# Experts' products as plain fp32 matmuls instead of three float32r matmuls on split operands

### What is the reference?

```python
def _L1_ffn_ref(x, gate_w, w1, w2):
    n, t, d = x.shape                      # 2, 2048, 256
    e = gate_w.shape[0]                    # 8 experts, hidden width 1024
    k = int(EXPERT_CAPACITY * t / e)       # 512
    scores = jnp.einsum('ntd,ed->nte', x, gate_w)
    probs = jax.nn.softmax(scores, axis=-1)
    g, m = jax.lax.top_k(probs.transpose(0, 2, 1), k)
    batch_idx = jnp.arange(n)[:, None, None]
    xin = x[batch_idx, m]
    h = jnp.einsum('nekd,edf->nekf', xin, w1)
    h = jax.nn.gelu(h, approximate=False)
    h = jnp.einsum('nekf,efd->nekd', h, w2)
    out_tok = g[..., None] * h
    out = jnp.zeros((n, t, d), dtype=x.dtype).at[batch_idx, m].add(out_tok)
    return out
```

### What was edited?

The masking, the remainders and the copies of the masked parts go, with their buffers and semaphores. The products read the fp32 tiles hg, h1 and w directly, one matmul call per chunk in place of three. The weights of two experts lie in two fp32 slots that the DMA fills; a slot is refilled when the second list of its expert has done its "down" products. The hidden tile h1 now holds all eight blocks in place of four, and "down" waits for its blocks one by one instead of for all eight parts.

```diff
-        w_in = sb("w_in", [P, 2, DC * F])
-        w_up = sb("w_up", [P, 2, 2, DC * F], F32R)
-        w_rest = sb("w_rest", [P, 2, 2, DC * F], F32R)
+        w = sb("w", [P, 2, 2, DC * F])
...
-                load(0)
-                with sp.Fori(1, E) as e:
-                    sp.wait_ge(sem("w_split"), e * WQ)
-                    load(e)
+                load(0, 0)
+                load(1, 1)
+                with sp.Fori(1, ITEMS) as i:
+                    for slot in range(2):
+                        sp.wait_ge(sem("down_mm"), i * 4 * SL + (2 * slot + 2) * SL)
+                        load(i * 2 + slot, slot)
...
-                with dve.Fori(0, LOOKS - WQ) as i:
-                    look(i, None)
-                dve.wait_ge(sem("w_in"), 32)
-                with dve.Fori(LOOKS - WQ, LOOKS) as i:
-                    look(i, i - (LOOKS - WQ))
+                with dve.Fori(0, LOOKS) as i:
+                    look(i)
...
-                def split(whole, rest, done, count, slot):
-                    to = masked[:, slot, :]
-                    if not (isinstance(count, int) and count <= 4):
-                        dve.wait_ge(sem("upper"), count - 4)
-                    dve.tensor_scalar(to.bitcast(I32), whole.bitcast(I32), UPPER, None, ALU.bitwise_and)\
-                        .then_inc(sem("masked"), 1)
-                    dve.wait_ge(sem("masked"), count)
-                    dve.tensor_tensor(rest, whole, to, ALU.subtract).then_inc(sem(done), 1)
...
-                            act.wait_ge(sem("h1_split"), i * 4 * FT + n * FT + f - 3)
-                            act.activation(h1[:, f % 4, :], ph[:, f % 2, :], ACT.Gelu).then_inc(sem("gelu"), 1)
-                            if f > 0:
-                                put(h1_up[:, f - 1, :], splits(i, n, ahead) + f, ring(n, f - 1))
-                        put(h1_up[:, FT - 1, :], splits(i, n, ahead) + FT, ring(n, FT - 1))
+                            act.activation(h1[:, f, :], ph[:, f % 2, :], ACT.Gelu).then_inc(sem("gelu"), 1)
...
-                        pe.wait_ge(sem("hg_split"), (i * 4 + n + 1) * DC)
+                        pe.wait_ge(sem("hg"), (i * 4 + n + 1) * DC)
                         if b == 0:
-                            pe.wait_ge(sem("w_split"), (i - 1) * 2 * WQ + (e2 + 1) * WQ)
-                        pe.wait_ge(sem("upper"), splits(i, n, ahead))
+                            pe.wait_ge(sem(f"w_in{e2}"), i * 32)
                         for f in range(FT):
                             pe.wait_ge(sem("gelu"), i * 4 * FT + n * FT + f - 1)
-                            m = in_parts(ph[:, f % 2, :], DC, lambda c, part: part(w_up, w_rest)[
-                                :, e2, 0, c * F + f * P:c * F + (f + 1) * P],
-                                lambda c, part: part(hg_up, hg_rest)[:, c, :])
+                            for c in range(DC):
+                                m = pe.matmul(ph[:, f % 2, :], w[:, e2, 0, c * F + f * P:c * F + (f + 1) * P],
+                                              hg[:, c, :], start=(c == 0), stop=(c == DC - 1))
                             m.then_inc(sem("up_mm"), 1)
...
-                        pe.wait_ge(sem("h1_split"), i * 4 * FT + (n + 1) * FT)
-                        pe.wait_ge(sem("upper"), splits(i, n, ahead) + FT)
                         for s in range(SL):
                             pe.wait_ge(sem("scaled"), i * 4 * SL + n * SL + s - 1)
-                            m = in_parts(po[:, s % 2, 0:D], FT,
-                                         lambda f, part: part(h1_up, h1_rest)[:, f, s * P:(s + 1) * P],
-                                         lambda f, part: part(w_up, w_rest)[:, e2, 1, f * D:(f + 1) * D])
+                            for f in range(FT):
+                                if s == 0:
+                                    pe.wait_ge(sem("gelu"), i * 4 * FT + n * FT + f + 1)
+                                m = pe.matmul(po[:, s % 2, 0:D], h1[:, f, s * P:(s + 1) * P],
+                                              w[:, e2, 1, f * D:(f + 1) * D], start=(f == 0), stop=(f == FT - 1))
                             m.then_inc(sem("down_mm"), 1)
```

More of the change, by code:

```diff
@@ L10 @@
 I32 = mybir.dt.int32
-F32R = mybir.dt.float32r
 ALU = mybir.AluOpType
@@ L39 @@
 FT = F // P
-UPPER = -4096
 BITS = 30
@@ L81 @@
 PER_BLOCK.update({f"kq_in{slot}": DS // SLOTS * 16 for slot in range(SLOTS)})
-PER_TURN = dict(gt_mm=4 * DC, hg=4 * DC, hg_split=4 * DC, up_mm=4 * FT, gelu=4 * FT, h1_split=4 * FT,
-                down_mm=4 * SL, scaled=4 * SL)
+PER_TURN = dict(gt_mm=4 * DC, hg=4 * DC, up_mm=4 * FT, gelu=4 * FT, down_mm=4 * SL, scaled=4 * SL)
 def shape_constants():
@@ L1362, in experts @@
         PARTS = 5
-        WQ = 2 * DC * F // K
         samelist = sb("samelist", [P, P])
@@ L1393, in experts @@
         ids = sb("ids", [P, NL * SL], U32)
-        w_in = sb("w_in", [P, 2, DC * F])
-        w_up = sb("w_up", [P, 2, 2, DC * F], F32R)
-        w_rest = sb("w_rest", [P, 2, 2, DC * F], F32R)
+        w = sb("w", [P, 2, 2, DC * F])
         xg = sb("xg", [P, 2, SL, D])
         hg = sb("hg", [P, DC, K])
[L1400 to L1405, removed]
+        h1 = sb("h1", [P, FT, K])
         ys = sb("ys", [P, 2, SL, D])
@@ L1410, in experts @@
         po = ps("po", [P, 2, 512])
-        def flat(x):
-            return x.rearrange("p a b -> p (a b)")
         def by_tile(x, j):
@@ L1419, in experts @@
         ITEMS = NL // 4
[L1426 to L1435, removed]
         def every_turn(eng, a_turn):
@@ L1444, in _, with load @@
             def _(sp):
-                def load(e):
+                def load(e, slot):
                     for n, w_d in enumerate((w1_d, w2_d)):
-                        sp.dma_start(w_in[:, n].rearrange("p (c f) -> p c f", c=w_d.shape[1] // P),
+                        sp.dma_start(w[:, slot, n].rearrange("p (c f) -> p c f", c=w_d.shape[1] // P),
                                      w_d[bass.ds(e, 1)].rearrange("e (c p) f -> p (e c) f", p=P))\
-                            .then_inc(sem("w_in"), 16)
+                            .then_inc(sem(f"w_in{slot}"), 16)
                 for name, dst in (("bitsf", bitsf[:, :]), ("samelist", samelist[:, :]),
@@ L1484, in _, with look @@
                 do(dve.tensor_copy(seg[:, :].rearrange("p (j n) -> p j n", j=ST), pt[:, :, 0:P]))
-                def look(i, q):
+                def look(i):
                     dve.tensor_tensor(cand[:, :], thr[:, :].broadcast_to([P, 3]), bitsu[:, bass.ds(i * 3, 3)],
@@ L1494, in look @@
                     dve.tensor_reduce(cnt[:, :], hit[:, :, :], AX_X, ALU.add).then_inc(sem("t_cnt"), 1)
-                    if q is not None:
-                        whole, to = (x[:, bass.ds(q * K, K)] for x in (flat(w_in[:, :, :]), flat(masked[:, :, :])))
-                        dve.tensor_scalar(to.bitcast(I32), whole.bitcast(I32), UPPER, None, ALU.bitwise_and)\
-                            .then_inc(sem("masked"), 1)
-                        dve.wait_ge(sem("masked"), q + 1)
-                        dve.tensor_tensor(flat(w_rest[:, 0])[:, bass.ds(q * K, K)], whole, to, ALU.subtract)\
-                            .then_inc(sem("w_split"), 1)
                     dve.wait_ge(sem("t_all"), i + 1)
@@ L1605, in _ @@
                     slots_of(m, m)
-                for c in range(DC):
-                    dve.wait_ge(sem("hg"), PER_TURN["hg"] + c + 1)
-                    split(hg[:, c, :], hg_rest[:, c, :], "hg_split", WQ + c + 1, (WQ + c) % 4)
                 def a_turn(dve, i, ahead):
@@ L1612, in a_turn @@
                         b = n % 2
[L1613 to L1626, removed]
                         for c in range(SL):
@@ L1636, in a_turn @@
                                 gb1[:, b * D:(b + 1) * D], ALU.mult, ALU.mult).then_inc(sem("scaled"), 1)
[L1637 to L1643, removed]
                             if n % 2 == 1 and ahead and c < 2:
@@ L1656, in _ @@
                     .then_inc(sem("prob_exp"), 1)
[L1658 to L1665, removed]
                 def modulated(k_count, b):
@@ L1677, in a_turn @@
                             act.wait_ge(sem("up_mm"), i * 4 * FT + n * FT + f + 1)
-                            act.wait_ge(sem("h1_split"), i * 4 * FT + n * FT + f - 3)
-                            act.activation(h1[:, f % 4, :], ph[:, f % 2, :], ACT.Gelu).then_inc(sem("gelu"), 1)
-                            if f > 0:
-                                put(h1_up[:, f - 1, :], splits(i, n, ahead) + f, ring(n, f - 1))
-                        put(h1_up[:, FT - 1, :], splits(i, n, ahead) + FT, ring(n, FT - 1))
+                            act.activation(h1[:, f, :], ph[:, f % 2, :], ACT.Gelu).then_inc(sem("gelu"), 1)
                         if ahead or n < 3:
                             modulated((i * 4 + n + 1) * DC, (n + 1) % 2)
[L1687 to L1697, removed]
                 modulated(PER_TURN["gt_mm"], 0)
-                for c in range(DC):
```

(8 more changed lines are left out.)

### Where does the old version spend its time?

How to read it: one execution, slowest core, us unless ns; L and a number is a source line. 1 busy time by engine, 2 the same in 40 slices (tenths; PEclk the granted TensorE clock), 3 DMA queues, 4 the chain that set the end, 5 groups by cost and what they waited for, 6 DMA issues and landing times. The chain is left out here.

```text
span 2122.8 us, 40322 instructions
## 1 busy us (share of the span) xinstructions
PE 1756.6 (83%) x12344; PEld 1509.6 (71%) x12344; DVE 1595.8 (75%) x3146; ACT 1301.5 (61%) x2316; POOL 1439.4 (68%) x836
## 2 busy tenths in 40 slices
PE   5578998988989989899898999976641199999996
PEld 5456787877878878778787787875531188888886
DVE  3336898888888888889888898886537777777773
ACT  0257777877777777778777787865310055555552
POOL 0005999998999988989889899989930224444442
PEclk9779999999999999999999999988865599999999
DMA  4001332222322233232223322323220113333331
GB/s 165 15 1 49 68 65 61 67 57 73 65 61 75 51 69 63 58 75 60 62 63 60 74 65 61 62 58 71 62 69 3 62 27 91 79 89 80 88 57 21
DMA packets 110366, 132.76 MB, mean 63 GB/s; under 512 B 7968, under 2 KB 103072, under 8 KB 109984
## 3 DMA queue, kind: packets, MB, share of 16 engines
q1 hardware_dynamic: 97680, 113.04, 22.3%
q0 software_dynamic: 12288, 16.79, 4.5%
q10 hardware_dynamic: 272, 1.57, 0.2%
HBM read 105.68 MB, written 17.30 MB: 58 GB/s over the span
## 5 line engine op out<-in xcount | busy, mean ns | idle before, releaser
L1071 DVE TENSOR_TENSOR_SCAN st<-pD,last,st 128x256 f32<-128x256 f32 x1024 | 693.5, 731 | 136.8 <-PE pD L1022 111.8
L1090 POOL TENSOR_TENSOR st<-u,kqb 128x1024 f32<-128x1024 f32 x256 | 605.1, 2364 | 80.8 <-DMA kqb<-kq_rows 65.8
L1080 POOL TENSOR_TENSOR sq<-st,kqb 128x1024 f32<-128x1024 f32 x256 | 605.1, 2364 | 26.1 <-DVE st L1071 21.2
L1052 ACT ACTIVATE decT<-ndT,ones_s,kkT 128x512 f32 (+1 forms) x512 | 407.3, 806 | 79.7 <-PE pD L1022 74.8
L1039 PE MATMUL pY<-ident_s,sq 128*128 128x128 f32 x2048 | 321.7, 282 | 61.0 <-POOL sq L1080 60.7
L1022 PE MATMUL pD<-ident_s,decT 128*128 128x128 f32 x2048 | 322.7, 282 | 59.4 <-DVE st L1071 54.1
L1022 PEld LDWEIGHTS pD<-ident_s,decT 128*128 128x128 f32 x2048 | 248.1, 145 | 115.1 <-DVE st L1071 68.1
L1039 PEld LDWEIGHTS pY<-ident_s,sq 128*128 128x128 f32 x2048 | 246.2, 145 | 78.3 <-POOL sq L1080 74.7
L1808 POOL DMA_INDIRECT y_out<-ys,ids x64 | 108.9, 1701 | 239.1 <-DVE ys L1633 145.5
L1753 PE MATMUL po<-w_up,h_up 128*128 128x256 f32 x512 | 147.1, 287 | 19.0 <-DVE h_rest L1592 14.5
L1797 POOL DMA_INDIRECT xg<-xn_rows,ids x64 | 68.6, 1072 | 130.8 <-DVE gates L1580 111.6
(11 more groups left out here) (268 smaller groups left out, 3771.6 us busy)
## 6 DMA issues: line engine op xcount, KB each, us to landing
kqb<-kq_rows SPq DMA_DIRECT2D x256, 256.0 KB, 4.5
w_in<-w_d SPq DMA_DIRECT2D x16, 1024.0 KB
ndT<-ndS SPq DMA_DIRECT2D x16, 512.0 KB, 3.4
xt<-x_in SPq DMA_DIRECT2D x16, 256.0 KB, 2.8
y_out<-xo SPq DMA_DIRECT2D x16, 256.0 KB, 4.6
xn_rows<-xnC SPq DMA_DIRECT2D x16, 256.0 KB, 2.1
W<-weights SPq DMA_DIRECT2D x1, 3505.5 KB, 22.2
wmod<-wmod ACTq DMA_DIRECT2D x1, 1536.0 KB, 11.4
```

What stands on the lines that cost most here:

```text
L1052: act.activation(decT[:, m % 2, t, :], turn2(ndT, it, NT * DI, t * DI, DI), ACT.Identity, bias=ones_s[:, 0:1], scale=turn2(kkT, it, NT * D ...
L1071: dve.tensor_tensor_scan(run, pD[h][:, k2 * TB:(k2 + 1) * TB], run, last[:, bass.ds(later(it) * (DS * DT) + m * DT + k, 1)], ALU.mult, ALU ...
L1080: pool.tensor_tensor(sq[:, m % 2], st[:, m % 4], kqb[:, m % SLOTS, 1, :].unsqueeze(1).broadcast_to([P, DT, TB]), ALU.mult).then_inc(sem("r ...
L1090: pool.tensor_tensor(st[:, m % 4], turn2(u, it, DT * TB).rearrange("p (k t) -> p k t", k=DT), kqb[:, m % SLOTS, 0, :].unsqueeze(1).broadca ...
```

### What were the times without the change?

| | |
|---|---|
| time, median of 3 runs | 2129.67 us (2128.49 to 2129.84) |
| profiled execution: time, span | 2124.66 us, 2122.8 us |
| TensorE busy, share of the span | 1756.6 us, 83% |
| VectorE busy | 1595.8 us, 75% |
| ScalarE busy | 1301.5 us, 61% |
| GpSimd busy | 1439.4 us, 68% |
| mean granted TensorE clock | 0.934 |

### What happened to the run time?

The kernel now needs 2.2% more time.

The changed kernel takes 2175.28 us (median of 4 runs, 2171.08 to 2177.25) against 2129.08 us for the kernel before: a ratio of 1.0219, with a 95% interval from 1.0203 to 1.0235. It is slower by 46 us; the forecast was 2175 us. The profiled execution has a span of 2175.5 us.

The account below looks back on a forecast made before the run. TensorE was taken as the limit in the experts' lists: 78 us more matmul time less vanishing waits made lists 49 us longer; savings before them, 2 us and 2 us, left +45 us: 2175 us, range 2167 to 2185 us.

Parts of the forecast that it names:

- The price of a plain product: Experts' lists, TensorE: a plain fp32 product costs 0.86 us at 128x512 and 0.43 us at 128x256.
- the extra matmul time: Experts' lists: plain products take 27.6 us a list against 22.7 us, so 4.9 us more, 78 us in all.
- the waits that vanish: Experts' lists: about 29 us of waits for splits and for VectorE's queue should nearly all go.
- the list time of 463 us: All lists after the change: 441 + 13 + 6 + 3 = 463 us, 49 us more than before.
- 22 us of transposes, routing matmuls and slow clock: Experts' lists, beside the products: 13 us of transposes, some 6 us of routing matmuls, 3 us more in the sum.
- cover the last gelu: Between up and down in a list: transposes and first seven blocks hide the last gelu, so waits nearly all vanish.
- Neither the weight loads nor VectorE came to bind: Experts' lists: weights have two lists' time to land and VectorE is nearly idle, so neither should bind.
- What comes before the lists: Before the lists: first list starts 2 us sooner without its split; eight looks lose 0.28 us of weight splitting each, 2 us.
- The strongest way to the other side: Experts' lists: plain records under 0.38 us for 512 columns, not 0.43, would give about 2120 us; chance of faster 0.02.

### Why was the prediction right, and where two of its terms were off?

The main cause of the result is the price of a plain fp32 product on TensorE, the engine that the expert lists were waiting for anyway. One 128x512 product takes 13.73/16 = 0.86 us plain and 10.91/16 = 0.68 us as three float32r matmuls; one 128x256 product takes 13.81/32 = 0.43 us against 11.51/32 = 0.36 us. Over 16 lists that is 82.6 us, measured between the changed kernel and one that differs from it only in having three float32r matmuls on unsplit operands (lists of 462.3 and 379.7 us). That kernel leaves the remainders out and uses the weights of two experts for all eight.

- The price of a plain product was read from the layers, which already use them. The price of 0.86 and 0.43 us that this gave is what the expert lists paid. The record count was the trap: a plain product is two records, and each of them takes nearly twice the time of a float32r record (0.43 us against 0.23 us at 512 columns), so the fall of a list from 144 records to 96 is no fall in work. At the full clock granted there, 0.858 us is 0.858 x 2400 / 512 = 4.0 cycles a column, the three float32r matmuls 0.682 x 2400 / 512 = 3.2.
- The Trainium skill states, on the page "FP8 and Floating Point Precision", section "TensorE Precision Notes", that true fp32 makes four passes through the array. The 4.0 cycles a column agree with it if a pass takes about as long as a float32r record, 1.07 cycles a column here (10.91/48 = 0.227 us at 512 columns).
- The prediction put the extra matmul time at 78 us and the waits that vanish at about 29 us. Both were sized too small by nearly the same: 82.6 and 33.8 us were measured. The step that missed is that the 11.78 us of a down group in the kernel before were taken as pure matmul price. With the splits gone the same 96 records take 11.51 us; 0.27 us a list, 4 us in all, belonged to the price of the splits. All told, the splits cost 26.5 us of idle time of TensorE and 7.3 us of longer matmul groups. The error did not reach the forecast: the list time of 463 us was added up from the plain products, 441 us, and 22 us of transposes, routing matmuls and slow clock, and the 29 us were only what was left of the 413.5 us of before, so what the one term lacked the other lacked too. A slip of 1 us is in the 441 us: 16 products at 0.86 us and 32 at 0.43 us are 27.5 us a list, not 27.6 us, and 27.54 us were measured (13.73 + 13.81). The lists took 462.3 us.
- That the whole time came within 0.3 us of the forecast is luck: the runs of the kernel before alone lie between 2118.86 and 2129.84 us.
- That the waits would nearly all vanish held: TensorE was busy for 115.61 of 115.70 us of a turn. The transposes and the products of the first seven hidden blocks cover the last gelu, as forecast: in the last list, which has no transposes, the gelu starts at 2147.65 us and lasts 0.60 us, beside the first down products, which start at 2147.45 us, and no wait stands in the chain. Neither the weight loads nor VectorE came to bind.
- What comes before the lists was forecast to shorten by 4 us, by the first list's split and by the weight splitting in eight looks of the routing; it shortened by 3.9 us, from 120.0 to 116.1 us.
- That the layers would not change was assumed without a word. In the profile of the changed kernel they take 7.7 us longer than in that of the kernel before, so that the profiled spans differ by 52.7 us while the medians differ by 46.2 us. The profiled execution of the kernel before lay 4.4 us under its median (2124.66 against 2129.08 us), that of the changed kernel 2.0 us above (2177.25 against 2175.28 us). Code of the layers was not touched, and in three other kernels, two with the changed kernel's order and one with that of before, the routing starts at 1576.2, 1577.3 and 1572.3 us, against 1575.4 us before and 1583.1 us after. So nothing ties the 7.7 us to the change; what they are was not settled. The mean granted clock over the middle of the layers was 0.98 in the changed kernel's profile and 0.99 before, but one of the other kernels also had 0.98 and none of the delay.
- The strongest way to the other side was that plain records would run faster in this dense stage than in the layers. They ran at the same pitch as there, 0.43 us for 512 columns (13.73/32).

Taking the split away was worth 33.8 us of list time by itself: with three float32r matmuls on unsplit operands the kernel took 2088.85 us, 35 us less than the kernel before beside it (2123.86 us). The split was off TensorE but not off its path, since the last hidden block of each list had to pass gelu, mask and remainder before down could start. With plain products and all the splitting left in, TensorE waited 19.1 us for the last remainder, 16 times, and the kernel took 2199.52 us.

### What carries over to other kernels?

Where TensorE is the limit, work taken off VectorE and ScalarE gives back TensorE's idle time in that stage and little more, so read that figure first and set the new matmul time against it. Here TensorE was idle for 7.6 us of a 104.6 us turn; with three float32r matmuls on unsplit operands the turn took 95.1 us, 9.5 us less, as the matmul groups behind a gap got shorter too. Price a matmul form by the pitch at which its records follow one another in a dense stretch, and count how many records one call makes; neither the number of calls nor the mean duration of a record tells it. By the mean durations at 512 columns, 0.60 us for a plain record and 0.39 to 0.40 us for a float32r one, two of the one and three of the other would cost the same; their pitches are 0.43 and 0.23 us. With three float32r matmuls for up and plain products for down, nothing split, the kernel took 2124.77 us, level with the kernel before; what a mixed form costs with up's splitting left in was not measured, so this is no gain shown.

### What did the runs show of the hardware that was not expected?

Three float32r matmuls against one plain product stand as 3.2 to 4.0 cycles a column at 512 columns and 3.4 to 4.0 at 256 (11.51/32 and 13.81/32 us at 2.4 GHz): a float32r record is a little dearer than a quarter of a plain product, and dearer at the smaller width.

Down groups that start after a gap in TensorE's work took about 0.27 us longer than the same records without a gap ahead: 11.78 against 11.51 us with float32r, 14.08 against 13.81 us with plain products. The timeline shows where this lies. The first three rows are the start of a down group behind a gap in the kernel before; the last two are the end of an up group and the whole down group behind it, without a gap, in the kernel with three float32r matmuls and no splits.

```profile
2097.08 0.39 PE L1753 MATMUL po<-w_up,h_up 128*128 128x256 f32 x1 [1.88 <-DVE h_rest L1592]
2097.30 0.28 PE L1753 MATMUL po<-w_rest,h_up 128*128 128x256 f32 x1
2097.42 0.27 PE L1753 MATMUL po<-w_up,h_rest 128*128 128x256 f32 x1
2060.49 0.39 PE L1660 MATMUL ph<-hg,wr 128*128 128x512 f32 x1
2060.72 11.67 PE L1672 MATMUL po<-wr,h 128*128 128x256 f32 x96
```

Behind the gap the second record starts 0.22 us after the first, where the others follow at 0.12 us: 0.10 us. Without a gap the group starts at 2060.72 us, 0.16 us before the last up record ends at 2060.88 us, and the chain of waits counts it only from that end. The two make up the 0.27 us to within rounding: a gap costs its own length, the overlap with the group ahead, and a slower first step. The ends of matmul records are modelled in the profile, so the 0.16 us is less sure than the sum.
